# Offset convolutions of three deformable layers: weights stationary and 512 pixels streamed, instead of pixels stationary and offset channels streamed

## The chip, the cores and the metric

The kernel runs on one core of one Trainium2 chip. The metric is the device time of one execution in microseconds; the profiled execution also has a span, from its first to its last instruction. "Upper" and "lower" level of TensorE's clock are 2.4 and 1.2 GHz; a granted clock of 1.0 is the upper one, 0.5 the lower.

## The reference

A network of four blocks on 16 images of 64 channels and 32 x 32 pixels: an attention with a learned position bias, a deformable convolution, a linear attention, a dynamic convolution, each followed by a mixture of experts. The change is in the second block's convolution. It holds three deformable depthwise convolutions in a row, with kernels of 3, 5 and 7 taps a side, on 16, 32 and 48 channels, each reading the one before. For each:

```python
off1 = conv2d(xs[1], w_off2, b_off2, pad=1, dil=1)          # 18 offset channels: y and x of 9 taps
y1 = deform_depthwise(xs[1], off1, w_def2, ks=3, pad=1, dil=1)
c3_in = jnp.concatenate((y1, xs[2]), axis=1)                # then 50 offset channels of 25 taps
...                                                         # then 98 offset channels of 49 taps
```

`deform_depthwise` samples the image bilinearly at every pixel and tap, at the tap's place plus its offset, and sums the samples with the tap's weight.

## The kernel before, in words

`attention_to_deformable` runs the first block (attention and experts) and the deformable convolutions at once. A loop over 8 image pairs (`IMAGE_PAIRS`) has 176 slots in its body. Each slot holds one step of the attention and the experts for an image two ahead (`before`, 88 slots an image) and one unit of gathering and combining for the pair at hand. Every engine has its own list of these slots, written out in the same order; semaphores tie them together.

The units come in six visits: conv0 of image a and of image b (slots 0 to 7 and 8 to 15; a unit is a tile of 128 pixels with 9 taps), conv1 of a and b (16 to 39, 40 to 63; three units a tile, 9, 8 and 8 taps), conv2 of a and b (64 to 119, 120 to 175; seven units a tile, 7 taps each). For a unit, GpSimd issues one indirect gather per tap (L1153), which fetches the four corners of 128 samples; it may run ahead of VectorE by the four buffers of `def_patches` less one, so the gathers of unit n wait until unit n-3 is combined. VectorE combines (`combine`, L1795 to L1809): it weights the corners, sums them, applies the tap weights and sums the taps.

While one visit's units run, the offsets of the next visit are made. At the visit's first slot TensorE transposes the staged image (`turn_image`, L1428) and ScalarE places it in shifted copies (`place_image`, L1588). Then `convolve` computes the offsets tile by tile, `tiles_at` spreading the 8 pixel tiles over the slots: slots 1 to 5 of a conv0 visit, the 17 slots from the third on of a conv1 visit, 49 of a conv2 visit. For a tile, each product takes 128 pixels of the placed image as the stationary operand and streams the offset weights of one kernel row and one pair of copies (18, 50 or 98 columns); 6, 15 or 28 products (L1459) and a product with the bias and the pixel's coordinates (L1461) accumulate in PSUM. Part of the products use 64 of the 128 array rows: one of two pairs of copies in conv0, one of three in conv1, one of four in conv2. After the last tile `offsets_ready` is raised. At `prepare_at` (the last slot but one of a conv0 visit, the last but four of the others) VectorE, after that slot's combining, turns offsets into positions, indices and corner shares (`prepare`, L1761 to L1775). GpSimd's first gather of the next visit waits for the indices (L1770).

In TensorE's list a slot is: `before` (an attention unit is the next unit's scores, L1272, two rounds of four transposes, L1285, and two of value products, L1295; an expert step is L1304, L1310, L1323), then `turn_image` if it is a visit's first slot, then `convolve`. In VectorE's list it is `before` (L1706 for an attention unit, L1741 for an expert step), then `combine`, then `prepare`. In ScalarE's list it is `before` (an exponential, L1533, and two copies of transposed probabilities, L1540; or an expert's activation, L1561), then `place_image`. Slots 0 to 2 and 88 to 90 are the normalization, the query, key and value products (L1344, L1345) with VectorE's head split, and the transposes of the heads. Ahead of the loop, conv0's offsets for image 0 are made with nothing beside them.

An fp32 product shows in the trace as two TensorE records, called passes here.

## Time and profile before

| | us |
|---|---|
| median of 3 runs (18561.45 to 18573.39) | 18567.21 |
| the profiled execution's own time | 18547.02 |
| its span | 18544.5 |
| the loop over image pairs, eight turns | from about 1179 to 15110 |
| mean granted clock of TensorE | 0.764 |

Shares of the span: TensorE 74%, VectorE 66%, GpSimd 56%, ScalarE 26%. These are averages over stages with different limits. The rows that show one stage, one wait or one stretch of time are in the section below.

### The profile page before, as it was taken

How to read it: one execution, taken by the hardware profiler on the slowest of the kernel's cores; microseconds unless marked ns; L12 is line 12 of the kernel's file. 1: busy time of each engine (PE TensorE's matmuls, PEld its weight loads, DVE VectorE, ACT ScalarE, POOL GpSimd, SP SyncE). 2: the span in 40 equal slices, each digit the busy share in tenths (PEclk: the TensorE clock that was granted, in tenths of full speed). 3: DMA queues.
4: the chain of work that ended last, by engine and by line, in shares of the span. 5: the costliest groups of instructions: out<-in, count | busy, mean ns of one | idle time of the engine just before them, and what ended most of it. 6: DMA issues, size and time to landing. Idle time of an engine off the chain costs nothing. (4 is left out here: it accounts for less than half of the span.)

```text
span 18544.5 us, 188107 instructions
## 1 busy us (share of the span) xinstructions
PE 13684.8 (74%) x59492; PEld 8420.2 (45%) x59492; DVE 12216.1 (66%) x14819; ACT 4799.3 (26%) x7494; POOL 10355.8 (56%) x10838
## 2 busy tenths in 40 slices
PE   5787767776777677777667776777677757888877
PEld 3455444543544354445444544544354424444432
DVE  2235775677467756765775577467756777888885
ACT  2422222222222222222222222222222223222235
POOL 0037776777677777777776777677767751000012
PEclk9877776777687677767776777677667768998988
DMA  1012332233223222322332233223322320000000
GB/s 37 19 27 68 84 93 58 69 88 89 54 73 92 77 59 75 95 65 65 81 95 58 69 86 90 54 73 91 84 55 77 91 66 6 0 0 0 0 5 16
DMA packets 791787, 1106.77 MB, mean 60 GB/s; under 512 B 479936, under 2 KB 587553, under 8 KB 789997
## 3 DMA queue, kind: packets, MB, share of 16 engines
q0 software_dynamic: 440320, 864.71, 17.7%
q1 hardware_dynamic: 350536, 230.80, 5.4%
q8 instruction: 444, 7.27, 0.2%
q14 instruction: 487, 3.99, 0.1%
HBM read 1047.77 MB, written 49.00 MB: 59 GB/s over the span
## 5 line engine op out<-in xcount | busy, mean ns | idle before, releaser
L1153 POOL DMA_INDIRECT def_patches<-def2a_table,def_index x3136 | 2989.1, 953 | 1139.4 <-issue 925.9
L1153 POOL DMA_INDIRECT def_patches<-def2b_table,def_index x3136 | 2974.8, 949 | 1004.5 <-issue 938.9
L1799 DVE TENSOR_TENSOR def_patches<-def_patches,def_sums_ps 128x1344 f32<-128x1344 f32 (+3 forms) x1408 | 1975.2, 1403 | 2358.0 <-DMA def_patches<-def1b_table,def_index 756.6
L1295 PE MATMUL pre_ps<-pre_work,attn_value 128*32 128x128 f32 x18432 | 3263.3, 336 | 0.0
L1801 DVE TENSOR_REDUCE def_sums_ps<-def_patches 128x336 f32<-128x1344 f32 (+3 forms) x1408 | 3094.7, 2198 | 48.6
L1295 PEld LDWEIGHTS pre_ps<-pre_work,attn_value 128*32 128x32 f32 x18432 | 2273.4, 135 | 780.5 <-issue 563.6
L1540 ACT ACTIVATE pre_work<-pre_ps 128x512 f32<-128x512 f32 x2304 | 1375.6, 597 | 4335.0 <-PE pre_ps L1285 4312.1
L1285 PE MATMUL pre_ps<-ident,pre_work 128*128 128x128 f32 x9216 | 2033.7, 360 | 557.0 <-ACT pre_work L1533 528.8
L1459 PE MATMUL def_wide_ps<-def_off_w,def_image 128*128 128x98 f32 (+4 forms) x12640 | 2301.8, 318 | 3.6 <-ACT def_image L1593 3.6
L1272 PE MATMUL pre_ps<-attn_turned 64*128 64x512 bf16 x2304 | 867.8, 464 | 1832.8 <-DVE attn_low L1706 1598.2
L1706 DVE CUSTOM_DVE_ANT_0 pre_logits<-pre_ps,attn_bias 128x1024 f32<-128x1024 f32 x1152 | 1410.6, 1224 | 1189.1 <-PE pre_ps L1272 749.2
L1459 PEld LDWEIGHTS def_wide_ps<-def_off_w,def_image 128*128 128x128 f32 (+1 forms) x12640 | 1970.7, 216 | 427.5 <-issue 177.6
L1533 ACT ACTIVATE pre_work<-pre_logits,attn_low 128x1024 f32<-128x1024 f32 x1152 | 1319.6, 1145 | 2973.5 <-DVE attn_low L1706 2973.0
L1285 PEld LDWEIGHTS pre_ps<-ident,pre_work 128*128 128x128 f32 x9216 | 1309.6, 179 | 1612.2 <-issue 1452.3
L1153 POOL DMA_INDIRECT def_patches<-def1a_table,def_index x1600 | 1515.0, 947 | 633.0 <-issue 481.0
L1153 POOL DMA_INDIRECT def_patches<-def1b_table,def_index x1600 | 1526.6, 954 | 487.6 <-issue 485.8
L2482 DVE SCALAR_TENSOR_TENSOR lin_depthwise<-lin_wide,lin_depth,lin_depthwise 128x1024 f32<-128x1024 f32 x1152 | 1480.3, 1285 | 41.3
L1153 POOL DMA_INDIRECT def_patches<-def0a_table,def_index x576 | 546.9, 949 | 1499.3 <-DVE def_index L1770 1178.6
L2290 POOL COPY lin_stage<-normed 128x512 f32 x32 | 18.7, 613 | 2135.4 <-PE lin_image_ps L2302 2056.4
L2338 PE MATMUL lin_work<-lin_merged,lin_image 128*128 128x384 f32 (+1 forms) x3328 | 1161.4, 504 | 0.0
L1272 PEld LDWEIGHTS pre_ps<-attn_turned 64*128 64x128 bf16 x2304 | 134.1, 98 | 2102.1 <-DVE attn_low L1706 1792.7
L2338 PEld LDWEIGHTS lin_work<-lin_merged,lin_image 128*128 128x128 f32 (+1 forms) x3328 | 625.4, 194 | 566.2 <-issue 95.5
(314 smaller groups left out, 14255.3 us busy)
## 6 DMA issues: line engine op xcount, KB each, us to landing
attn_bias<-bias_windows SPq DMA_DIRECT2D x576, 240.0 KB
def_patches<-def2a_table,def_index POOLq DMA_INDIRECT x3136
def_patches<-def2b_table,def_index POOLq DMA_INDIRECT x3136
def_patches<-def1a_table,def_index POOLq DMA_INDIRECT x1600
def_patches<-def1b_table,def_index POOLq DMA_INDIRECT x1600
def_patches<-def0a_table,def_index POOLq DMA_INDIRECT x576
def_patches<-def0b_table,def_index POOLq DMA_INDIRECT x576
def_stage<-mid_normed SPq DMA_DIRECT2D x34, 256.0 KB
```

Source lines behind the costliest of these rows:

```text
L1153: nc.gpsimd.indirect_dma_start(patches[:, n % BUFFERS, (t - first) * s.patch:(t - first + 1) * s.patch], None, v.table[:], bass.IndirectOf ...
L1272: last = nc.tensor.matmul(front[:, halves[half]], turned[rows, 0, h // 2, t * P:t * P + P], turned[rows, 1, h // 2, halves[half]], start=T ...
L1285: last = nc.tensor.transpose(middle[:, j * P:j * P + P], probs[:, i % 2, at * P:at * P + P], c["ident"][:])
L1295: last = nc.tensor.matmul(back[lane:lane + LANE, t * P:t * P + P], value[:, at, h, :], probs_t[:, i % 2, at * P:at * P + P], start=(at == ...
L1459: nc.tensor.matmul(to, image[rows, x, first:first + ROWS, :].rearrange("c h w -> c (h w)"), s.off_w[rows, n, :], start=(n == 0), stop=False)
L1533: nc.scalar.activation(probs[:, unit % 2, :], logits[:, unit % 2, :], ACT.Exp, scale=-1.0, bias=low[:, unit:unit + 1], accum_out=row_sum[: ...
L1540: nc.scalar.activation(probs_t[:, unit % 2, halves[half]], middle, ACT.Copy).then_inc(taken.sem, 1)
L1706: v_.tensor_tensor_reduce(logits[:, unit % 2, :], front, window, -1.0, HUGE, ALU.add, ALU.min, low[:, unit:unit + 1]).then_inc(biased.sem, 1)
L1799: step.then(v_.tensor_tensor(corners, corners, over(shares, one), ALU.mult))
L1801: step.then(v_.tensor_reduce(by_tap, flat.rearrange("p (k f c) -> p k c f", f=4, c=one), AX, ALU.add))
L2338: last = nc.tensor.matmul(to[:, 0:dense], pixels, merged[rows, n, :], start=(n == 0), stop=(n == LIN_PAIRS - 1))
L2482: total = v.scalar_tensor_tensor(to, pixels, weight, to, ALU.mult, ALU.add)
```

## The change

Each product of the offset convolution now has the weights of one kernel row and one pair of copies as the stationary operand (18, 50 or 98 columns) and streams half of the image's pixels, 512, twice. The result lies with offset channels on partitions and pixels along them, in both banks of `wide_ps`, and accumulates over all products; the unit of work that is spread over slots is no longer a pixel tile but a product (7, 16 or 29 with the bias). The slots for it are one fewer. In the slot behind them (`turn_at`, one ahead of `prepare_at`) ScalarE copies the result from PSUM to SBUF (`copy_offsets`), into memory that it shares with `def_cell` and `def_over_cell`, TensorE waits for that copy and transposes it back tile by tile into `offsets_ps` (`turn_offsets`), and VectorE's `prepare` waits for the transposes. ScalarE's copy also waits until the visit's first unit is combined. The rest of the kernel is as it was.

```diff
@@ -838,17 +838,19 @@
         self.units = [(j, *piece) for j in range(TILES) for piece in self.pieces]
         count = len(self.units)
 
-        self.tiles_from = 1 if count == TILES else 2
+        self.products_from = 1 if count == TILES else 2
         self.prepare_at = count - (2 if count == TILES else 5)
-        self.conv_slots = self.prepare_at - self.tiles_from
-
-    def tiles_at(self, u):
-
-
-        at = u - self.tiles_from
+        self.conv_slots = self.prepare_at - 1 - self.products_from
+        self.turn_at = self.products_from + self.conv_slots
+        self.products = self.side * self.x_pairs + 1
+
+    def products_at(self, u, of):
+
+
+        at = u - self.products_from
         if not 0 <= at < self.conv_slots:
             return range(0)
-        return range(at * TILES // self.conv_slots, (at + 1) * TILES // self.conv_slots)
+        return range(at * of.products // self.conv_slots, (at + 1) * of.products // self.conv_slots)
 
     def copies(self, x_pair):
 
@@ -887,6 +889,8 @@
         self.image_ready = shared("image_ready", 2 * conv.side)
         self.table_ready = k.counter(f"{name}_table_ready", 16 * 4 * ROWS)
         self.offsets_ready = shared("offsets_ready")
+        self.offsets_copied = shared("offsets_copied")
+        self.offsets_turned = shared("offsets_turned")
         self.positions_taken = shared("positions_taken")
         self.indices_ready = shared("indices_ready")
         self.doubled = shared("doubled")
@@ -1024,8 +1028,9 @@
         def_stage = k.sbuf(ctx, "def_stage", [P, 2, TILES, 2, C])
         hold = k.sbuf(ctx, "def_hold", [P, 2, TILES, C])
         position = k.sbuf(ctx, "def_position", [P, TILES, 2 * most])
-        cell = k.sbuf(ctx, "def_cell", [P, TILES, 2 * most])
-        over_cell = k.sbuf(ctx, "def_over_cell", [P, TILES, 2 * most])
+        cells_of = k.sbuf(ctx, "def_cells", [P, 2, TILES * 2 * most])
+        cell, over_cell = (cells_of[:, i].rearrange("p (t n) -> p t n", t=TILES) for i in range(2))
+        by_offset = cells_of[:].rearrange("p i n -> p (i n)")[0:2 * most, 0:N]
         index = k.sbuf(ctx, "def_index", [P, 2, TILES, most], U32)
         share = k.sbuf(ctx, "def_share", [P, 2, TILES, most, 4])
         widest = max((end - first) * s.patch for s in convs for _, first, end in s.pieces)
@@ -1447,20 +1452,33 @@
                 turn_stage(v.which, v.turned)
                 pe.wait_ge(*v.image_ready.now(pair))
 
-            def convolve(p, pair, tiles):
+            def convolve(p, pair, products):
                 v = visits[p]
                 s = v.conv
-                for j in tiles:
-                    to = offsets_ps[:, j, 0:2 * s.taps]
-                    for n in range(s.side * s.x_pairs):
+                for n in products:
+                    for half in range(2):
+                        to = wide_ps[0:2 * s.taps, halves[half]]
+                        if n == s.products - 1:
+                            last = nc.tensor.matmul(to, s.off_b[:], pixel[:, halves[half]], start=False, stop=True)
+                            continue
                         y, x = divmod(n, s.x_pairs)
                         rows = s.copies(x)
-                        first = j * ROWS + y * s.gap + MARGIN - s.pad
-                        nc.tensor.matmul(to, image[rows, x, first:first + ROWS, :].rearrange("c h w -> c (h w)"),
-                                         s.off_w[rows, n, :], start=(n == 0), stop=False)
-                    last = nc.tensor.matmul(to, pixel[:, j * P:j * P + P], s.off_b[:], start=False, stop=True)
-                    if j == TILES - 1:
+                        first = half * H // 2 + y * s.gap + MARGIN - s.pad
+                        last = nc.tensor.matmul(to, s.off_w[rows, n, :],
+                                                image[rows, x, first:first + H // 2, :].rearrange("c h w -> c (h w)"),
+                                                start=(n == 0), stop=False)
+                    if n == s.products - 1:
                         last.then_inc(v.offsets_ready.sem, 1)
+
+            def turn_offsets(p, pair):
+                v = visits[p]
+                both = 2 * v.conv.taps
+                pe.wait_ge(*v.offsets_copied.now(pair))
+                k.settle(pe)
+                for j in range(TILES):
+                    last = nc.tensor.transpose(offsets_ps[:, j, 0:both], by_offset[0:both, j * P:j * P + P],
+                                               c["ident"][0:both, 0:both])
+                last.then_inc(v.offsets_turned.sem, 1)
 
             def finish(which, pair):
                 pe.wait_ge(*visits[4 + which].doubled.now(pair))
@@ -1482,13 +1500,15 @@
             for v in visits[::2]:
                 v.turned.counter.open_with(pe)
                 v.offsets_ready.counter.open_with(pe)
+                v.offsets_turned.counter.open_with(pe)
             last_turned[0].counter.open_with(pe)
             gated[0].counter.open_with(pe)
             for slot in range(slots):
                 which, q = divmod(slot, IMAGE_SLOTS)
                 before(q, which)
             turn_image(0, 0)
-            convolve(0, 0, range(TILES))
+            convolve(0, 0, range(visits[0].conv.products))
+            turn_offsets(0, 0)
             with pe.Fori(0, IMAGE_PAIRS) as pair:
                 for slot in range(slots):
                     which, q = divmod(slot, IMAGE_SLOTS)
@@ -1498,7 +1518,10 @@
                         if p == len(visits) - 1:
                             finish(0, pair)
                         turn_image(*next_visit(p, pair))
-                    convolve(*next_visit(p, pair), v.conv.tiles_at(u))
+                    following = next_visit(p, pair)
+                    convolve(*following, v.conv.products_at(u, visits[following[0]].conv))
+                    if u == v.conv.turn_at:
+                        turn_offsets(*following)
                 finish(1, pair)
 
         @block.scalar
@@ -1596,6 +1619,12 @@
                     else:
                         act.sem_inc(v.image_ready.sem, 1)
 
+            def copy_offsets(p, pair):
+                v = visits[p]
+                both = 2 * v.conv.taps
+                act.wait_ge(*v.offsets_ready.now(pair))
+                nc.scalar.activation(by_offset[0:both], wide_ps[0:both], ACT.Copy).then_inc(v.offsets_copied.sem, 1)
+
             def finish(which, pair):
                 v = visits[4 + which]
                 act.wait_ge(*combined.now(pair, v.end()))
@@ -1615,11 +1644,13 @@
             for v in visits[::2]:
                 v.image_ready.counter.open_with(act)
                 v.doubled.counter.open_with(act)
+                v.offsets_copied.counter.open_with(act)
             last_ready[0].counter.open_with(act)
             for slot in range(slots):
                 which, q = divmod(slot, IMAGE_SLOTS)
                 before(q, which)
             place_image(0, 0)
+            copy_offsets(0, 0)
             with act.Fori(0, IMAGE_PAIRS) as pair:
                 for slot in range(slots):
                     which, q = divmod(slot, IMAGE_SLOTS)
@@ -1629,6 +1660,9 @@
                         if p == len(visits) - 1:
                             finish(0, pair)
                         place_image(*next_visit(p, pair))
+                    if u == v.conv.turn_at:
+                        act.wait_ge(*combined.now(pair, v.base + 1))
+                        copy_offsets(*next_visit(p, pair))
                 finish(1, pair)
 
         @block.vector
@@ -1754,7 +1788,7 @@
                 s = v.conv
                 taps = s.taps
                 both = slice(0, 2 * taps)
-                dve.wait_ge(*v.offsets_ready.now(pair))
+                dve.wait_ge(*v.offsets_turned.now(pair))
                 pos, cells, above = (t[:, :, both] for t in (position, cell, over_cell))
                 ints = above.bitcast(I32)
 
```

## Rows read from the trace of the kernel before

**Rows 1.** The page's first part: busy us, share of the span and instructions of each engine.
```profile
PE 13684.8 (74%) x59492; PEld 8420.2 (45%) x59492; DVE 12216.1 (66%) x14819; ACT 4799.3 (26%) x7494; POOL 10355.8 (56%) x10838
```

**Rows 2.** Busy us by stretch: one image pair, then 2000 us behind the loop.
```profile
core 0: us, PE busy (x) PEld busy (x) DVE busy (x) ACT busy (x) POOL busy (x), PEclk, DMA share, GB/s
4674.60:6426.10 1751.50, 1268.90 (x5856) 825.42 (x5856) 1151.06 (x1448) 428.06 (x654) 1260.97 (x1328) 0.73 0.30 76
15500.00:17500.00 2000.00, 1784.97 (x5214) 896.51 (x5215) 1732.40 (x1271) 417.44 (x870) 17.53 (x30) 0.90 0.00 0
```

**Rows 3.** GpSimd's waits (us, times, longest): eight pairs; last line, the one pair.
```profile
POOL def_patches L1153 <- DVE def_index L1770: 1423.5, 17, 1178.6
POOL def_patches L1153 <- DVE def_parts L1805: 275.2, 148, 23.5
POOL def_patches L1153 <- DVE def_stage L1805: 147.9, 8, 21.7
...
POOL def_patches L1153 <- issue: 396.1, 1300, 0.3
```

**Rows 4.** Timeline of GpSimd, that pair: start, us, instruction, [idle before <- releaser].
```profile
4716.93 0.94 POOL L1153 DMA_INDIRECT def_patches<-def0a_table,def_index  x1 [21.12 <-DVE def_stage L1805]
...
4762.61 0.94 POOL L1153 DMA_INDIRECT def_patches<-def0b_table,def_index  x1 [12.28 <-DVE def_index L1770]
...
4873.10 1.15 POOL L1153 DMA_INDIRECT def_patches<-def1a_table,def_index  x1 [20.91 <-DVE def_index L1770]
...
5652.73 0.94 POOL L1153 DMA_INDIRECT def_patches<-def2a_table,def_index  x1 [23.52 <-DVE def_parts L1805]
```

**Rows 5.** VectorE's waits in that pair: us, times, longest.
```profile
DVE def_patches L1799 <- DMA def_patches<-def1a_table,def_index: 86.6, 19, 7.9
```

**Rows 6.** Timeline of VectorE in that pair: the start of the two prepares.
```profile
4759.60 0.31 DVE L1761 TENSOR_SCALAR def_position<-def_wide_ps 128x144 f32<-128x144 f32 x1 [4.90 <-PE def_wide_ps L1461]
...
4868.56 0.57 DVE L1761 TENSOR_SCALAR def_position<-def_wide_ps 128x400 f32<-128x400 f32 x1 [16.26 <-PE def_wide_ps L1461]
```

**Rows 7.** TensorE's work on `def_wide_ps` by stretch: conv0, conv1, ahead of the loop.
```profile
core 0: us, PE busy (x), PEclk, DMA share, GB/s
4722.60:4760.00 37.40, 20.36 (x98) 0.68 0.11 21
4787.00:4869.00 82.00, 56.60 (x256) 0.62 0.17 34
1145.00:1176.00 31.00, 30.31 (x112) 0.50 0.37 70
```

**Rows 8.** All of TensorE's work in one of these stretches, same columns.
```profile
4787.00:4869.00 82.00, 82.00 (x367) 0.62 0.17 34
```

**Rows 9.** Timeline from 5567: TensorE's conv2 tile, VectorE behind it, GpSimd's last gather.
```profile
5567.12 15.47 PE L1459 MATMUL def_wide_ps<-def_off_w,def_image 128*128 128x98 f32 x56
...
5588.01 1.22 DVE L1741 TENSOR_TENSOR pre_work<-pre_work,pre_ps 128x1024 f32<-128x1024 f32 x1 [13.25 <-ACT pre_work L1561]
...
5589.37 1.55 DVE L1799 TENSOR_TENSOR def_patches<-def_patches,def_sums_ps 128x1344 f32<-128x1344 f32 x1
...
5575.69 0.95 POOL L1153 DMA_INDIRECT def_patches<-def2a_table,def_index  x1 [0.30 <-issue]
```

**Rows 10.** Timeline of TensorE behind the loop: fp32 passes of 512 and 384 columns.
```profile
15512.69 10.60 PE L2327 MATMUL lin_work<-lin_image,lin_point 64*128 64x512 f32 x12 [1.27 <-ACT lin_image L2406]
...
15536.79 8.85 PE L2338 MATMUL lin_work<-lin_merged,lin_image 128*128 128x384 f32 x26
...
15613.36 3.60 PE L2363 MATMUL lin_work<-lin_depthwise,lin_group 128*128 128x512 f32 x8
```

**Rows 11.** Timeline, ScalarE's and TensorE's nearest rows to a copy and eight transposes.
```profile
4676.99 1.02 ACT L1519 ACTIVATE pre_channels<-pre_ps 64x1024 f32<-64x1024 f32 x1 [3.24 <-PE pre_ps L1336]
...
4676.90 1.79 PE L1428 MATMUL def_wide_ps<-ident,def_stage 128*128 128x128 f32 x8
...
4773.81 1.06 PE L1428 MATMUL def_wide_ps<-ident,def_stage 128*128 128x128 f32 x8
```

**Rows 12.** Timeline of slot 5: ScalarE's copy of probabilities, TensorE's 18-column passes.
```profile
4754.07 0.60 ACT L1540 ACTIVATE pre_work<-pre_ps 128x512 f32<-128x512 f32 x1 [1.91 <-PE pre_ps L1285]
...
4754.95 2.02 PE L1459 MATMUL def_wide_ps<-def_off_w,def_image 64*128 64x18 f32 x12
```

## The prediction

> **What bounds the kernel now.** I read the page's busy shares first [rows 1]: no engine is above 74% of the span, so no whole-run average names the bound. The activity by stretches then separates the loop over image pairs, where nearly all gathers lie, from what follows, where GpSimd is all but idle [rows 2]. The change touches only the loop and its opening. In the one pair shown, 1751.5 us long, GpSimd issues 1328 gathers and is busy 1261.0 us. In a list of its waits [rows 3], 396.1 us stand between gathers whatever else happens, 0.30 us each. Together that is 1657 us: a floor of 95% of the pair that the change doesn't touch. The other 94 us are GpSimd waiting for VectorE, and only there can TensorE's work cost time. Over the eight pairs these waits sum to 668 us, 84 per pair (the 1178.6 us ahead of the first gather taken off) [rows 3].
>
> Four waits make most of it [rows 4]: 21.1 us at unit 5, 12.3 us at the first gather of conv0's second image, 20.9 us at conv1's first gather, 23.5 us at unit 93. In conv1's first visit VectorE itself waits 86.6 us for gathers [rows 5], so what GpSimd gains ahead of it is passed on.
>
> Which of the four hang on the offset products? At conv1's first gather the reader sees VectorE idle 16.26 us for the last offset product before it computes positions, from 4852.3 to 4868.6 [rows 6]. In the 82 us up to there TensorE has 56.6 us of offset products [rows 7] and is busy throughout, at a mean granted clock of 0.62 [rows 8]. At conv0's second image the same wait is 4.9 us [rows 6]. At unit 93 the cause lies nine slots earlier: a whole pixel tile of conv2's offsets, 56 passes in 15.47 us, stands in TensorE's queue ahead of an expert product; VectorE idles 13.25 us, and its next combining starts at 5589.37 although GpSimd had finished that unit's gathers at 5576.64 [rows 9]. Unit 5 waits behind query, key and value products and the head split; no offsets are in it.
>
> **The change, part by part.** Each fp32 product shows as two passes. *Removed:* per image 8 tiles of 6, 15 and 28 products and a bias each: 112, 256 and 464 passes, streaming 18, 50 and 98 columns past 128 freshly loaded pixel columns. Conv1's 256 take 56.6 us [rows 7]. *Added:* per image 7, 16 and 29 products in two halves: 28, 64 and 116 passes, each of 512 columns. Nearest rows: 8 fp32 passes of 512 columns in 3.60 us, 0.45 each, at the clock's upper level (2.4 GHz), and 12 in 10.60 us, 0.88 each, at the lower (1.2 GHz) [rows 10]. These are the two bounds. The rows disagree on the level to expect: those 12 use 64 of the array's 128 rows and stayed low to their end, while passes of 384 columns on all 128 rows ran 26 in 8.85 us, at the upper level. Two thirds of conv1's products use 128 rows, a third 64. I give each product the level of the row it is nearest to: two thirds at 0.45 and one third at 0.88 make 0.60 us a pass.
>
> The Trainium skill (TensorE: Matmul & The Clock Gate, "Part 1: The HAM clock gate") says that activity releases the throttle and idleness brings it back; by that a dense stream would run high throughout, which is rival B. The 12 low passes speak against it, the 26 for it.
>
> *Copy and turn, added once per visit:* ScalarE copies up to 98 x 1024 values; a 64x1024 copy took 1.02 us. Eight 128-column transposes took 1.06 to 1.79 us [rows 11]. With ScalarE's 0.60 us copy of the probabilities ahead of it [rows 12] and handoffs of an estimated 0.2 to 1 us, TensorE stands still or turns for 3 to 4.7 us; I take 4. Behind that wait lie the next unit's scores. ScalarE's own new wait is for work that ended slots earlier, and its next exponential comes 1 us later. In the four visits outside the first two no gather waits on this: GpSimd's buffers hold three units of at least 7 gathers, 1.25 us each, and positions are made five units ahead. Uncovered, it would cost 4 us a visit, 128 us in all.
>
> *The sums, per pair.* (1) conv1's first gather: 64 passes at 0.60 are 38.4 us against 56.6, less the turn 4: 14 us earlier. The wait shown is 20.9; the 16 index waits of the eight pairs average 15.3 [rows 3], so with 12.3 for the other one this averages 18.3, which leaves about 4. Bounds: 64 x 0.45 = 28.8 closes the whole 18.3; 64 x 0.88 = 56.3 and a turn of 4.7 lose 4.4. (2) conv0's second image: from slot 2 on the products now take 20.4 us in four slots [rows 7]; after it is 24 passes in three slots and a turn: 14.4 + 4 = 18.4, a gain of 2; bounds 10.8 + 3.3 (gain 6.3) and 21.1 + 4.7 (loss 5.4). (3) Unit 93: the burst of 15.5 us becomes at most one product a slot, 1.8 to 3.5 us. VectorE's late combining can then start when its gathers land, an estimated 1.7 us after 5576.64, against 5589.37: 11 us. Lower bound: three such products on the path, 3 x 3.5 = 10.5 against 15.5: 5 us. What is late next is the chain of normalize, products and split, which leaves 12.5 us of this wait. (4) The smaller waits shrink by perhaps 1 (bounds 0 and 3). Sum: 14 + 2 + 11 + 1 = 28, times eight: 224 us.
>
> Ahead of the loop nothing hides conv0's offsets: eight tiles at the lower level, 30.3 us [rows 7]; after it 28 x 0.88 + 1.0 + 1.8 + 0.3 = 27.7. Gain 2.6 (at the upper level 28 x 0.45 + 1.0 + 1.1 + 0.3 = 15, gain 15). Total 227.
>
> The profiled execution took 18547.0 us (span 18544.5 and 2.5 around it); less 227 it is 18320. The median of the runs shown, 18567.2, is 20.2 above it, so I forecast 18340.
>
> A rule that speaks against the change: the Trainium skill (the same page, "Step-by-step: what each phase is for", FILL) has a product's time go purely by the columns streamed. This leads to rival D.
>
> **The rivals.** A is the forecast above. *B, the upper level throughout:* for it the 26 passes in 8.85 us, against it the clock of 0.62 there now. Per pair 18.3 + 6.3 + 11 + 3 = 38.6, with the opening's 15: 324 us, 18243. *C, the lower level throughout:* in the first two visits the 88 passes and two turns lose 4.4 + 5.4, and three products on the path to unit 93 leave a gain of 5 there: a loss of 4.8 per pair, 38 us, less 2.6: 18603, slower by 0.2%. With the full 11 us it comes out at 18555. It decides from a mean pass of 0.83 (with 5 us) to 0.89 us (with 11), where gains and losses cancel. For it speak the 64-row passes that never rose, against it that two products in three use all rows. *D, narrow passes already cheap, slower:* if time went by columns, 18- and 50-column passes would cost 0.016 and 0.044 us at the upper level, 2 and 11 us for the two convolutions; the new ones, 12.6 and 28.8, would add 28 us a pair, with two turns 36: 290 us, 18857. Against it: 12 of the 18-column passes took 2.02 us at the upper level, 0.17 each, with a weight load beside every one [rows 12]. The trace disagrees with FILL for the narrow passes and agrees for the wide ones. *E, gains given back:* GpSimd comes earlier to unit 93 and waits longer there, and only (3) stays: 88 us, 18479. Against it: VectorE waits for gathers on the way there [rows 5].
>
> **How the numbers follow.** A 0.55, B 0.20, E 0.12, C 0.10, D 0.03. Two runs of this kernel can be told apart from about 0.2%, 37 us. A, B and E are faster, but for a low tail of A: 0.84. C lies within 0.2% for the most part: same 0.10 with that tail; slower 0.06 with D and the end of C. The range leaves out C and D (0.13) and the outermost of B: 18250 to 18515.
>
> **What would show each step.** Offset passes per pair falling from 1664 to 416, at 0.45 to 0.88 us; the wait at conv1's first gather falling to about 4 us and that at unit 93 to about 12, while unit 5's 21 us stays; VectorE's 13.25 us ahead of the expert weighting gone; pairs some 28 us shorter. Wrong: if passes average above 0.83 us, if unit 93's wait stays at 23, if a wait for turned offsets replaces the one for the products, or if GpSimd's floor of 1657 us moves.

## The result, and the profile after

The changed kernel took 18242.01 us (median of 4 runs, 18223.94 to 18258.19) against 18570.3 us for the kernel before (4 runs): a ratio of 0.9823, 95% interval 0.9806 to 0.984. It is 328 us faster where 227 were forecast, and just below the range. The profiled execution has a span of 18222.2 us, 322.3 less than before.

The page's first part, then GpSimd's waits over all eight pairs (us, times, longest), answer to [rows 1] and [rows 3]:

```profile
PE 12786.4 (70%) x49816; PEld 6724.9 (37%) x49816; DVE 12220.0 (67%) x14819; ACT 4854.9 (27%) x7543; POOL 10353.8 (57%) x10838
```

```profile
POOL def_patches L1158 <- issue: 3194.8, 10482, 0.7
...
POOL def_patches L1158 <- DVE def_index L1804: 1181.7, 10, 1177.0
...
POOL def_patches L1158 <- DVE def_parts L1839: 175.3, 97, 12.4
POOL def_patches L1158 <- DVE def_stage L1839: 150.1, 8, 21.7
```

The three waits for VectorE account for the gain. Leaving out the one ahead of the first gather (1178.6 us before, 1177.0 after), the index waits fell from 244.9 to 4.7 us, those for combined parts from 275.2 to 175.3, and those for `def_stage` stayed at 150 (147.9 before). With the opening's 1.6 that is 339.5 us less. Gathers that no longer wait for VectorE show 0.30 us of issue instead: 17 us more than the 3177.4 us of before. 322 us are left, the span's difference.

In the third pair, the one shown before the change, now from 4606.77 to 6310.02 (1703.25 us, 48 shorter), the timeline of GpSimd shows where the four waits of [rows 4] stand now; the first gather of conv0's second image starts at 4682.57 after 0.31 us of issue:

```profile
4648.76 0.94 POOL L1158 DMA_INDIRECT def_patches<-def0a_table,def_index  x1 [21.13 <-DVE def_stage L1839]
...
4768.96 0.99 POOL L1158 DMA_INDIRECT def_patches<-def0b_table,def_index  x1 [0.31 <-DVE def_index L1804]
...
5540.90 0.94 POOL L1158 DMA_INDIRECT def_patches<-def2a_table,def_index  x1 [11.18 <-DVE def_parts L1839]
```

Unit 5's wait is what it was, conv0's and conv1's are gone, and unit 93's is half. The timeline of VectorE shows why: neither of its two prepares waits for a tile of products now, where it stood still for 4.90 and 16.26 us [rows 6].

```profile
4679.57 0.31 DVE L1795 TENSOR_SCALAR def_position<-def_wide_ps 128x144 f32<-128x144 f32 x1 [0.29 <-PE def_wide_ps L1479]
...
4765.24 0.57 DVE L1795 TENSOR_SCALAR def_position<-def_wide_ps 128x400 f32<-128x400 f32 x1
```

TensorE by stretch: first its work on `def_wide_ps` (the offset products and their turn) in slots 3 to 6 (conv0), in conv1's stretch and ahead of the loop, then all of its work in the first two, answering to [rows 7, 8]. "Slots 3 to 6" is, in every kernel here, the stretch from about VectorE's first attention step of an image to its fifth:

```profile
core 0: us, PE busy (x), PEclk, DMA share, GB/s
4657.36:4684.69 27.33, 10.98 (x30) 0.99 0.13 27
4706.70:4749.00 42.30, 29.56 (x64) 0.97 0.24 50
1156.00:1172.20 16.20, 15.86 (x28) 0.80 0.62 123
...
4657.36:4684.69 27.33, 24.50 (x126) 0.99 0.13 27
4706.70:4749.00 42.30, 42.30 (x149) 0.97 0.24 50
```

Conv1's 64 passes take 29.56 us, 0.46 each, at a granted clock of 0.97; its 256 narrow ones took 56.60 at 0.62. The same slots 3 to 6 in the kernel before, first the work on `def_wide_ps`, then all:

```profile
core 0: us, PE busy (x), PEclk, DMA share, GB/s
4725.38:4764.71 39.33, 17.98 (x90) 0.69 0.10 19
...
4725.38:4764.71 39.33, 38.64 (x186) 0.69 0.10 19
```

Subtracting gives attention's own work in these slots, 96 passes in either kernel (186 - 90, 126 - 30): 38.64 - 17.98 = 20.66 us before, 24.50 - 10.98 = 13.52 after. The change does not touch one of them, and they gained as much (7.1 us) as the offset products beside them (7.0). The slots together went from 39.33 to 27.33 us: the 12 us of the wait. The other pairs agree. In all eight, the granted clock of these slots is 0.58 to 0.69 before and 0.92 to 0.99 after, attention's own work 20.6 to 22.2 us before and 13.5 to 15.1 after.

The timeline of TensorE shows the passes one group at a time: scores, transposes and value products, eight of conv0's passes, ScalarE's copy waited for and the turn. A row merges passes on 128 and on 64 array rows and shows the first one's shape; the last two rows, from the list of groups by shape in conv1's stretch (busy us, mean ns of one, idle time before), keep them apart:

```profile
4660.24 0.60 PE L1277 MATMUL pre_ps<-attn_turned 64*128 64x512 bf16 x2
4660.77 0.66 PE L1290 MATMUL pre_ps<-ident,pre_work 128*128 128x128 f32 x4
...
4662.70 1.06 PE L1300 MATMUL pre_ps<-pre_work,attn_value 128*32 128x128 f32 x8
4663.60 3.70 PE L1467 MATMUL def_wide_ps<-def_image,def_off_w 128*18 128x512 f32 x8
...
4678.89 0.64 PE L1479 MATMUL def_wide_ps<-ident,def_cells 18*128 18x18 f32 x8 [0.68 <-ACT def_cells L1626]
...
L1467 PE MATMUL def_wide_ps<-def_image,def_off_w 128*50 128x512 f32 x40 | 18.4, 598 | 0.0
L1467 PE MATMUL def_wide_ps<-def_image,def_off_w 64*50 64x512 f32 x20 | 9.6, 599 | 0.0
```

A pass takes 598 ns in the mean with 128 rows and 599 with 64. And the slots behind unit 93's wait, where one tile's 56 passes took 15.47 us and VectorE idled 13.25 [rows 9], now hold this much:

```profile
5465.54 2.53 PE L1467 MATMUL def_wide_ps<-def_image,def_off_w 128*98 128x512 f32 x4
...
5466.43 1.22 DVE L1775 TENSOR_TENSOR pre_work<-pre_work,pre_ps 128x1024 f32<-128x1024 f32 x1 [0.21 <-DVE def_stage L1843]
...
5469.15 1.55 DVE L1833 TENSOR_TENSOR def_patches<-def_patches,def_sums_ps 128x1344 f32<-128x1344 f32 x1 [1.41 <-DMA def_patches<-def2a_table,def_index]
```

VectorE's expert weighting comes after an idle time of 0.21 us, and its next combining waits for gathers, not for TensorE.

### The profile page after: what moved, and what is told of

It reads as the page before. It is cut to its first block and busy times, and to the rows that moved or that the text cites. A ratio compares the mean times of both kernels' runs of the same rounds, so it can differ in the third digit from the quotient of the medians.

```text
span 18222.2 us, 168955 instructions
## 1 busy us (share of the span) xinstructions
PE 12786.4 (70%) x49816; PEld 6724.9 (37%) x49816; DVE 12220.0 (67%) x14819; ACT 4854.9 (27%) x7543; POOL 10353.8 (57%) x10838
## 5 line engine op out<-in xcount | busy, mean ns | idle before, releaser
L1300 PE MATMUL pre_ps<-pre_work,attn_value 128*32 128x128 f32 x18432 | 3222.4, 333 | 0.0
L1467 PE MATMUL def_wide_ps<-def_image,def_off_w 128*98 128x512 f32 (+5 forms) x3160 | 1603.8, 638 | 3.6 <-ACT def_image L1616 3.6
L1158 POOL DMA_INDIRECT def_patches<-def0a_table,def_index x576 | 547.1, 950 | 1499.9 <-DVE def_index L1804 1177.0
L1584 ACT ACTIVATE pre_work<-pre_ps,moe_b 128x1024 f32<-128x1024 f32 x288 | 320.6, 1113 | 1672.2 <-PE pre_ps L1309 1672.0
```

The lines of the kernel that those rows point to most:

```text
L1158: nc.gpsimd.indirect_dma_start(patches[:, n % BUFFERS, (t - first) * s.patch:(t - first + 1) * s.patch], None, v.table[:], bass.IndirectOf ...
L1300: last = nc.tensor.matmul(back[lane:lane + LANE, t * P:t * P + P], value[:, at, h, :], probs_t[:, i % 2, at * P:at * P + P], start=(at == ...
L1467: last = nc.tensor.matmul(to, s.off_w[rows, n, :], image[rows, x, first:first + H // 2, :].rearrange("c h w -> c (h w)"), start=(n == 0), ...
```

## The experiments

Two theories. **L**, the level: wide passes hold TensorE's clock near its upper level, and attention's units between them get faster too. **P**, the passes alone: only the products are shorter. A third, **I**, was that the parts help each other.

**One convolution at a time.** Three kernels, each with the change for one convolution and the old tile loop for the others:

```diff
+WIDE = (0,)        # (1,) and (2,) in the other two
...
 def convolve(p, pair, products):
+    if not s.wide:
+        return convolve_tiles(p, pair, products)
```

> Only conv0's offsets take the new form; conv1 and conv2 keep pixel tiles. Theory L (level): the wide passes hold TensorE's granted clock near 1.0 in slots 3 to 6, and the attention units between them get faster with it. Then the wait at conv0's second image falls from 12.3 us to under 1, although the passes themselves save at most 6.3, and the waits at conv1's first gather (18) and at unit 93 (22) stay: about 95 us less than the kernel before. Theory P (passes alone): the units between keep their times, the wait falls to 6 to 10 us, 20 to 50 us less. Theory I (interplay): that wait closed because of what conv1 and conv2 changed; here it stays above 10 us and the time within 20 us of before.

> Only conv1's offsets take the new form. L: in slots 9 to 12 the clock rises from 0.6 to near 1.0, the wait at conv1's first gather goes to 0 (its whole 18 us), the other three waits stay: about 145 us less than the kernel before. P: passes at a mean of 0.60 us and units at their old times leave a wait of about 4 us: 110 us less.

> Only conv2's offsets take the new form. All theories have the burst in slot 84 gone and unit 93's wait at about 12 us instead of 22: 88 us less than the kernel before, the waits of the first two visits unchanged. If something else shortened that wait, it stays near 22 and the time with it.

They took 18445.37, 18419.56 and 18479.6 us, beside 18567.52 for the kernel before on the same chip: 122, 148 and 88 us less, ratios 0.9929 (0.9911 to 0.9946), 0.9919 (0.9903 to 0.9936), 0.9951 (0.9934 to 0.9967). GpSimd's waits for indices and parts in each:

```profile
POOL def_patches L1163 <- DVE def_index L1832: 1339.4, 11, 1175.2
...
POOL def_patches L1163 <- DVE def_parts L1867: 232.7, 128, 24.7
```

```profile
POOL def_patches L1163 <- DVE def_index L1832: 1296.4, 17, 1187.6
...
POOL def_patches L1163 <- DVE def_parts L1867: 234.1, 146, 23.5
```

```profile
POOL def_patches L1163 <- DVE def_index L1832: 1421.2, 17, 1187.1
...
POOL def_patches L1163 <- DVE def_parts L1867: 164.9, 95, 12.3
```

With the first gather's wait (the longest) taken off, conv0 alone leaves 164.2 us of index waits, 20.5 a pair, nearly all at conv1; conv1 alone leaves 108.8, 13.6 a pair, at conv0's second image; conv2 alone leaves them at 234.1 and brings the waits for parts to 164.9. So each change closes its own wait, conv0's with nothing done to conv1: against P, which left 6 to 10 us of it, and against I. In conv0's kernel alone the granted clock of slots 3 to 6 is 0.92 to 0.99 in all eight pairs, as in the changed kernel.

The three gains sum to 358 us, 30 more than the whole gave. That is no more than the half-width of one of their intervals, but the traces show an overlap: in the first two kernels the waits for parts also fell, to about 233 us, although conv2's offsets were made as before. In five of the eight pairs of either kernel unit 93's wait is 12.3 to 17.3 us, in the other three 23.5 to 24.7. Two pairs of conv0's kernel, conv2's pixel tile and, nine slots on, unit 93's first gather:

```profile
3811.20 15.47 PE L1469 MATMUL def_wide_ps<-def_off_w,def_image 128*128 128x98 f32 x56
...
3897.26 0.94 POOL L1163 DMA_INDIRECT def_patches<-def2a_table,def_index  x1 [23.48 <-DVE def_parts L1867]
...
5550.92 8.68 PE L1469 MATMUL def_wide_ps<-def_off_w,def_image 128*128 128x98 f32 x56
...
5627.80 0.95 POOL L1163 DMA_INDIRECT def_patches<-def2a_table,def_index  x1 [12.35 <-DVE def_parts L1867]
```

The same 56 passes ran at a granted clock of 0.50 and of 1.00. In both kernels the tile is at the upper level in the five pairs with the short wait and at the lower in the three others. In the kernel before it was at the lower level in six pairs (22.3 to 23.5 us waited); at 0.91 and 1.00 in the other two the wait was 14.8 and 21.0, so the level is not all of it. So some 40 us of conv2's gain go with the level of its tile in these two kernels, and the sum counts them twice. What raised the level there is not shown.

**More products in conv0's place.** The changed kernel with conv0's products run twice; the first time round is overwritten:

```diff
-        self.products = self.side * self.x_pairs + 1
+        self.once = self.side * self.x_pairs + 1
+        self.products = self.once * (2 if n == 0 else 1)
...
```

> The changed kernel with conv0's products run twice, the first result overwritten: 28 more passes for each of its images, 24 of them in slots 2 to 4. L: the clock stays near 1.0 there, so the extra passes cost 24 x 0.43 = 10.3 us less a slack of 1 to 3: the wait at conv0's second image grows from 0.4 to 7 to 10 us, 55 to 80 us more than the changed kernel. TensorE then has more offset work there than before the change and GpSimd waits less than the 12.3 us of before. P: TensorE's offset work of 21.6 + 4 us against 20.4 before gives a wait of at least 17 us, 130 us more than the changed kernel.

18350.44 us (0.9881, 0.9864 to 0.9897), 108 above the changed kernel's median (on another chip). The index waits are 1289.6 - 1187.4 = 102.2 us, 12.8 a pair: more than L's 7 to 10 and than the 12.2 of the kernel before (97.2 us in eight pairs), below which L had it, and less than P's 17, so the run decides nothing by its time. In slots 3 to 6 the work on `def_wide_ps` grew from 10.98 to 22.00 us and attention's own from 13.52 to 16.59, by 14.1 us together, and the wait in that pair by 14.1: conv0's place has no slack left, which L's figure had assumed. Attention's part of it goes against L: the clock was to stay near 1.0 and is 0.84 in this pair, 0.84 to 0.87 in all eight. TensorE's timeline there, from a group of wide passes at the upper level to the next:

```profile
4690.10 5.53 PE L1469 MATMUL def_wide_ps<-def_image,def_off_w 128*18 128x512 f32 x12
...
4699.26 1.12 PE L1291 MATMUL pre_ps<-ident,pre_work 128*128 128x128 f32 x4 [0.69 <-ACT pre_work L1565]
...
4702.15 8.78 PE L1469 MATMUL def_wide_ps<-def_image,def_off_w 64*18 64x512 f32 x12
```

Sixteen wide passes (twelve in the first row, then four of the bias) ran at a clock of 1.00; the transposes 2 us behind them and most of the next twelve passes ran at 0.50. Wide passes do not hold the level by themselves.

**The level, moved.** The changed kernel with conv0's products of slots 2 and 3 run in slot 4, behind attention's second unit; nothing added:

```diff
+                    if p == 0:
+                        products = {1: range(0, 1), 4: range(1, 7)}.get(u, range(0))
                     convolve(*following, products)
```

> The changed kernel, but for conv0's second image the products of slots 2 and 3 (four of the seven) run in slot 4, after attention's unit 1, with the two that were there. No work is added. Theory L (the units between the passes run at the upper level because the wide passes run between them): in slots 3 and 4 attention's units fall back to the lower level, so that the four transposes of a probability tile take 1.11 us instead of 0.66, the clock of slots 3 and 4 is 0.5 to 0.7 ahead of the products instead of 0.96 to 1.00, and the wait at unit 8 comes back to 4 to 8 us: 30 to 60 us above the changed kernel. Theory P (the passes alone are faster, and their neighbours do not depend on them): the clock of the units stays, the wait stays under 2 us, the time is that of the changed kernel within 0.1%.

18265.38 us (0.9853, 0.9838 to 0.9868), against 18237.57 for the changed kernel on the same chip: 28 more, a little under L's 30 to 60, and each of the four runs is above all five of that kernel. The index waits are 1208.0 - 1172.8 = 35.2 us, 30 more. The timeline of TensorE, attention's first two units and the products:

```profile
4656.69 1.12 PE L1290 MATMUL pre_ps<-ident,pre_work 128*128 128x128 f32 x4 [0.69 <-ACT pre_work L1566]
4657.73 1.91 PE L1300 MATMUL pre_ps<-pre_work,attn_value 128*32 128x128 f32 x8
...
4660.40 0.66 PE L1290 MATMUL pre_ps<-ident,pre_work 128*128 128x128 f32 x4
4660.99 1.06 PE L1300 MATMUL pre_ps<-pre_work,attn_value 128*32 128x128 f32 x8
...
4663.47 9.16 PE L1467 MATMUL def_wide_ps<-def_image,def_off_w 128*18 128x512 f32 x20
```

Without products around it the first unit is back at the lower level (1.12 and 1.91 us, where 0.66 and 1.06 stood), as L has it. The second comes up by itself, which L did not expect, so the level returns less than L had. The stretch of slots 3 to 6 is 31.12 us long, 3.8 more than in the changed kernel; attention's own work is 16.32 of it, 2.8 more, and that is the level's part. P expected no change.

**Width or exchange?** The operands exchanged as in the change, but 128 pixels streamed, tile by tile:

```diff
-                    for half in range(2):
-                        to = wide_ps[0:2 * s.taps, halves[half]]
...
+                for j in products:
+                    at = slice(j * P, j * P + P)
+                    to = wide_ps[0:2 * s.taps, at]
...
```

> The changed kernel with the offset weights still stationary (18 to 98 columns loaded, not 128), but with 128 pixels streamed instead of 512, tile by tile as before the change; copy and transposes stay. Theory W (it is the dense long stream that holds TensorE's clock up): between the short passes the weight loads keep the streams apart as they did before, the granted clock of the slots around conv0's products stays near the 0.5 to 0.77 of before, conv0's wait at its second image's first gather (unit 8) comes back to 8 to 12 us, conv1's to 4 to 10, and the burst for one tile of conv2 leaves 12 to 20 us at unit 93: 18380 to 18480 us. Theory S (it is the exchange of the operands alone, with fewer columns to load): the level rises as in the changed kernel, conv0's and conv1's waits stay under 2 us, and only conv2's burst may cost something: 18240 to 18310 us.

18314.94 us (0.9891, 0.9874 to 0.9907). Its work on `def_wide_ps`, in conv1's stretch and in slots 3 to 6:

```profile
core 0: us, PE busy (x), PEclk, DMA share, GB/s
4742.70:4793.60 50.90, 39.72 (x256) 1.00 0.23 47
...
4681.15:4719.97 38.82, 17.13 (x80) 0.71 0.09 19
```

The time lies between S's range and W's, and neither theory was right about both convolutions. For conv1 the exchange is enough: the 256 passes of 128 columns run at a clock of 1.00 and take 39.72 us instead of 56.60, and the wait is gone. For conv0 it isn't, and not in one way: the clock is 0.70 or 0.71 in four pairs, this one with a wait of 11.7 us among them, and 0.83 to 0.85 in the other four, with waits of 5.9 to 7.0. All index waits are 1250.4 - 1186.5 = 63.9 us, 8.0 a pair. Unit 93's wait was at most 12.4 us, as in the changed kernel, with the burst of a tile still there, 8.5 us long at the upper level.

**What is late next.** Unit 5's 21 us and the 12 left at unit 93 stand behind normalize, QKV products and head split. Four kernels try this chain, and with it L in another place. The first puts products ahead of the second image's QKV, the second QKV ahead of the image's turn in slot 0, the third both:

```diff
+                    ahead = slot - IMAGE_SLOTS in (0, QKV_SLOT)
+                    if ahead:
+                        convolve(*following, products)     # six of the 29, then two
+                        products = range(0)
                     before(q, 2 * pair + 2 + which)
...
```

```diff
+                    if slot != QKV_SLOT:
+                        before(q, 2 * pair + 2 + which)
+                    if slot == 0:
+                        before(QKV_SLOT, 2 * pair + 2)
                     if u == 0:
...
```

> The changed kernel, but of the 29 products for conv2's second image six run in slot 88 ahead of the wait for the normalized tokens (TensorE idles 18.6 us there) and two ahead of QKV's own wait in slot 89; the rest is spread over the other slots. No work is added. Theory L (the level is set by what TensorE did just before, and lasts for its neighbours): the products start at the lower level and reach the upper, the 16 products of QKV fall from 15 us (0.93 us apart) to 8 or 9 us, and the wait at unit 93 goes from 12 us to 4 to 6: 8 x 7 us, 18180 to 18200 us. Theory P (wide passes are fast by themselves, and their neighbours' level does not depend on them): QKV stays at 15 us and the wait at 12 us, 18242 us, or up to 5 us a pair more, 18280, where the products are still running when the tokens come.

> The changed kernel, but in slot 0 the QKV products come before conv0's image is turned (they now wait for ScalarE's placing of that image, 4 us after the tokens were copied). No work is added or removed. If the 21 us wait at unit 5 is the chain normalize, QKV, head split, then QKV starts 4 us sooner and the wait falls by 4 us at the same level: 8 x 4 = 32 us, 18210 us. If conv0's products, which then start after QKV, are what ends last again, the 4 us come back at unit 8 (its wait of 0.4 us grows to 4) and the time stays at 18242 us.

> Both edits, products of conv2 around slot 88's QKV and QKV ahead of the image in slot 0. They touch different waits (units 93 and 5), so by theory L their gains add: about 56 + 32 us, 18150 to 18170 us. By theory P only the second counts: 18210 us.

On a chip with the kernel before at 18507.51 us they took 18227.78 (0.9843, 0.9827 to 0.986), 18209.42 (0.9834, 0.9818 to 0.985) and 18206.81 us (0.9831, 0.9814 to 0.9847). None can be told by its ratio from the changed kernel's 0.9823, so the traces have to speak. The first, TensorE's timeline in slots 88 and 89:

```profile
3782.77 14.04 PE L1470 MATMUL def_wide_ps<-def_image,def_off_w 128*98 128x512 f32 x28
...
3804.63 4.26 PE L1470 MATMUL def_wide_ps<-def_image,def_off_w 128*98 128x512 f32 x8
3808.82 0.59 PE L1352 MATMUL pre_ps<-attn_w_qkv,pre_channels 64*128 64x192 f32 x2
3809.34 0.59 PE L1353 MATMUL pre_ps<-attn_b_qkv,ones 1*128 1x192 f32 x2
...
3813.10 1.00 PE L1352 MATMUL pre_ps<-attn_w_qkv,pre_channels 64*128 64x192 f32 x2
3814.03 1.00 PE L1353 MATMUL pre_ps<-attn_b_qkv,ones 1*128 1x192 f32 x2
```

The QKV products start at the upper level, 0.52 us apart instead of 0.93, as L says; from the ninth on they are 0.93 apart again, with no gap in TensorE's work. The chain starts 2.9 us late behind the eight passes (the tokens were copied by 3805.90), QKV still takes 11.8 us of its 15, and the longest wait for parts, unit 93's, goes from 12.4 to 11.2: L's level for half of QKV, without L's gain of 7 us a pair. In the second the waits for `def_stage` fell from 150.1 to 119.3 us, the 4 us a pair that were expected. The third gave no more than the second, where 40 to 60 us more were expected.

The fourth makes QKV's bias a 65th row of its product:

```diff
-                        nc.tensor.matmul(to, channels[0:C, j * P:j * P + P], w_qkv[:], start=True, stop=False)
-                        last = nc.tensor.matmul(to, c["ones"][0:1, :], b_qkv[:], start=False, stop=True)
+                        last = nc.tensor.matmul(to, channels[0:C + 1, j * P:j * P + P], w_qkv[:], start=True, stop=True)
...
```

It ran beside the changed kernel and together with the second edit:

> The changed kernel itself, for a comparison on one chip with the three runs beside it: the same ratio to the kernel before as in its first timing, 0.982 (0.9806 to 0.984), by every theory.

> The changed kernel with QKV's bias as a 65th row of its product (a column of ones turned with the tokens), in place of eight products of one row: 8 products per image instead of 16. If the waits at units 5 and 93 (21 and 12 us in the changed kernel) are the chain normalize, QKV at the lower level, head split, then each falls by 8 x 0.93 = 7.5 us: 8 x 15 = 120 us below the changed kernel. Rival: another wait takes their place (conv0's second image at unit 8, or conv2's at 127), and half of it, 60 us, or less is seen.

> The bias as a row, and QKV ahead of the image in slot 0, which gave 4 us at unit 5 by itself. Where the two waits are one chain each, the gains add: 120 + 32 = 152 us below the changed kernel. Rival: with 11 us less at unit 5 GpSimd is sooner at unit 8, and conv0's products, which now start after QKV, are late there by 4 to 8 us a pair: 90 to 120 us below the changed kernel.

The changed kernel took 18237.57 us (0.9833, 0.982 to 0.9847), the bias row 18076.1 (0.9751, 0.9738 to 0.9765), both edits 18048.68 us (0.9737, 0.9723 to 0.975): faster than both kernels of this case by 2.6% and 1.0%. GpSimd's waits with the bias row, and TensorE's QKV there:

```profile
POOL def_patches L1157 <- DVE def_parts L1839: 101.8, 102, 9.0
...
POOL def_patches L1157 <- DVE def_stage L1839: 76.3, 11, 11.1
```

```profile
2874.16 5.12 PE L1349 MATMUL pre_ps<-attn_w_qkv,pre_channels 65*128 65x192 f32 x16 [3.30 <-ACT def_image L1610]
```

The changed kernel had 189.6 and 150.4 us on this chip: 162 less. The first gather's wait, ahead of which QKV runs for two images, fell from 1176.4 to 1155.1. That makes 183 us, and the profiled execution's span is 182.4 shorter (18063.3 against 18245.7); the medians differ by 161. 120 were expected, since QKV fell from 15.0 to 5.1 us and not to 7.5, and nothing was counted ahead of the loop. The two waits are this chain, and no other took its place. The second edit added 27 us of the 32 expected.

## Why the prediction was right or wrong, by its steps

Two terms of the sum failed: in (1) the price of a pass, and in (2) the untouched attention units between the products, whose gain was put at nothing.

*What bounds the kernel* held. GpSimd's busy time in the pair is 1262.3 us (1261.0 before), unit 5 still waits 21.1, and the span's gain is the fall of the other waits.

*(1) Conv1's first gather* was mis-sized in one term, the pass: 0.60 us taken, 0.46 measured, near the bound of 0.45. The step that failed is "I give each product the level of the row it is nearest to". The 12 low passes of [rows 10] did use 64 rows, but that is not what held them low: in conv1's stretch, at a clock of 0.97, passes on 64 and on 128 rows take the same time. The kernel before showed it too: the 26 passes read as "on all 128 rows" end with two on 64, at the same level, and right behind them stand two of 512 columns on 64 rows, 0.5 us each:

```profile
15545.48 1.02 PE L2333 MATMUL lin_work<-lin_point,lin_image 64*128 64x512 f32 x2
```

The whole 18.3 us closed instead of 14.

*(2) Conv0's second image* missed by most: 2 us forecast, 6.3 as the bound, about 12 measured. It took the gain from the offset products alone and left attention's units at their old times. The trace shows these 96 passes 7.1 us shorter, beyond the bound for a reason that it did not hold. That they are shorter by the clock's level, and that the exchange of conv0's products raised it, is shown by the eight pairs of the kernel with conv0 alone (0.92 to 0.99, against 0.58 to 0.69 before), and by the first unit of the kernel with late products. What sets the level stays open: more wide passes in the same place left it at 0.84 to 0.87, and shorter ones, of 128 columns, at 0.70 to 0.85.

Together the index waits gave 240 us where (1) and (2) had 8 x 16 = 128. This is the miss.

*(3) and (4), unit 93 and the small waits:* 8 x 12 = 96 us forecast, 99.9 measured in the waits for parts. The sum fits better than its terms: unit 93 gave 9.7 us a pair where 11 were forecast (174.2 us before, 96.5 after), the small waits 2.8 where 1 was. 12.5 us were to be left at unit 93; 11.2 stand there in the pair shown. That the burst costs it is shown by the kernel with conv2 alone, where 11.2 to 12.3 us are left in every pair; but the 15.5 us are its time at the lower level, and in conv0's kernel the same tile took 8.68 us at the upper, with 12.35 us waited.

*Copy and turn:* ScalarE's wait and copy cost TensorE 0.68 us ahead of conv0's turn and the turn 0.64, less than the 4 us taken; no gather waits on them in this pair.

*The opening:* 2.6 us forecast, 1.6 in the two traces, but by chance. The 28 passes took 15.86 us (0.57 each, clock 0.80), not 28 x 0.88, yet the image came 10.7 us later in this execution: its transposes start at 1150.76, at 1140.03 before. From there to the first gather it was 39.0 us before and 26.7 after: 12.3 less, near the 15 of the upper level. Why the image came later is not shown; in the kernels with conv1 or conv2 alone, where the opening is as before, it came at 1149.06 and 1148.58, and the first gather waited 1187.6 and 1187.1 us.

*The rivals.* B, with a chance of 0.20, gave 18243 us by the upper level throughout, and 18242 came. Its parts were not all right: it had 6.3 us for conv0, and 15 for the opening, of which the later image left 1.6. That its time came true is luck in part. Issue time of 17 us, which no case counted, sits on the other side. C fell with the level. D fell with conv1's stretch: the narrow passes were not cheap, 56.60 us for 256 where 64 wide ones took 29.56. E fell with unit 93's wait, which stayed at half. Of the signs named, 416 offset passes a pair and VectorE's vanished 13.25 us came as written; the mean pass did too, inside its bounds; the pair's 28 us became 48.

The Trainium skill (TensorE: Matmul & The Clock Gate, "Part 1: The HAM clock gate") says that the throttled state is the default, that activity releases it and idleness brings it back. The traces agree for the dense passes (0.97 in conv1's stretch), and the forecast should have given this more weight than 12 passes in another stage. They don't show idleness as the only way down: QKV's level fell in the middle of its products, without a gap, and with conv0's products twice it fell within 2 us of sixteen wide passes, 0.69 us of them idle.

## What to carry to other kernels

Where an engine's clock has two levels, an edit to one kind of instruction is also an edit to its neighbours on that engine: cost the whole stretch at either level, the untouched work too. Before a row from another stage sets a level, look for what else differs there than the shape. And add up what a wait list says: here three lines of it gave the gain to a few us, and the line that the change left alone named the next edit.

## What the runs showed of the hardware

Attention's units, untouched, went from 20.66 to 13.52 us in slots 3 to 6 when the products between them became wide (clock 0.69 and 0.99); with twice the wide passes the clock was 0.84. The same 56 passes of a conv2 tile took 15.47 us at 0.50 and 8.68 at 1.00. Fp32 passes of 512 columns took 598 ns on 128 rows and 599 on 64, at a clock of 0.97; sixteen of both kinds in a row took 7.33 us. QKV behind warm products ran 0.52 us a product and fell to 0.93 without a pause. Sixteen QKV products that changed between 64 rows and one took 15.0 us, eight of 65 rows 5.1: 0.47 and 0.32 us a pass at a granted clock of 0.50 and 0.54. All stream 192 columns; by the second figure sixteen products of 65 rows would take 10.2 us, an estimate, some 5 less than the changing pairs.
